# Two blocks of gated cross-attention and mixture of experts on one core: shared-network tiles inside the end of routing, and softmax sums inverted in 128 columns

### What is the reference?

```python
def attention(q, k, v):                  # both layers; 16 tiles of 128 tokens
    s = einsum('bqhd,bkhd->bhqk', q @ Wq + bq, k @ Wk + bk) / 4
    s = where(mask, s, -big)             # layer 0: causal; layer 1: by query
    return einsum('bhqk,bkhd->bqhd', softmax(s), v @ Wv + bv) @ Wo + bo

def layer0_ffn(x):                       # 16 experts, hidden 128
    wk, idx = top_k(softmax(x @ Wg.T), 2)
    z = sum_of_two_experts(x, idx, wk)   # (u * silu(g)) @ W2[e]
    return z + (us * silu(gs)) @ Ws2     # us, gs = split(x @ Ws1)

def layer1_ffn(x):                       # 8 experts, hidden 1024
    wk, idx = top_k(x @ router_w + router_b, 2)
    return sum_of_two_experts(x, idx, softmax(wk))

x = x + tanh(g_xattn[L]) * attention(layernorm(x), ctx, ctx)
x = x + tanh(g_ffn[L]) * ffn(layernorm(x))
```

### What does the change do?

The loop has four steps after the last tile where it had seven: in steps 18 and 19 the choice of several pairs' parts and the scatter of two and of three tiles' rows are done in one step. In layer 0 each of these four steps also does two tiles of the shared network; two more are done by DVE amid the tables, and six behind `slot_ok`. The down matmuls of a tile now come two tiles after its up matmuls. The tails are filled from four registers loaded at once in place of one loaded in each trip of a loop. For the softmax one matmul group puts the 16 heads' sums into 128 columns (four rows of each strip of 32 hold distinct sums, the pattern repeating), ACT copies the head outputs out of PSUM with the gate, DVE inverts 128 columns, eight matmuls spread the inverses over 256 columns, and DVE multiplies. Cut to its core:

```diff
-LAG = 7
-PEEL = (7, 10)
+LAG = 4
+PEEL = (7, 7)
+def step_is(t, *steps):
+    return isinstance(t.v, int) and t.v in steps
+def pair_at(t):
+    if not isinstance(t.v, int) or t.v < T:
+        return []
+    return [Tile(0, 2 * (t.v - T) + i) for i in range(2)]
+def rows_at(t):
+    if step_is(t, T + 2):
+        return [Tile(0, T - 5), Tile(0, T - 4)]
+    if step_is(t, T + 3):
+        return [Tile(0, T - 3), Tile(0, T - 2), Tile(0, T - 1)]
+    return [t.plus(-7)] if inside(t, -7) else []
+LEFT = [[Tile(0, q), Tile(0, q + 1)] for q in range(8, T, 2)]
...
-        def fill_tails(eng, L, first, done):
-            with eng.Fori(0, EXPERTS[L] // (1 + L)) as e:
-                after = nc.s_assert_within(eng.value_load(tail[0:1, bass.ds((1 + L) * e + first, 1)]), 0, EXPERTS[L] * REGION - P,
-                eng.dma_start(xg[L][bass.ds(after, P), :], zeros[:]).then_inc(done, 16)
+        def fill_tails(eng, L, first, n, done):
+            regs = [eng.alloc_register(f"tail{L}_{first}_{i}") for i in range(4)]
+            for e in range(first, first + n, 4):
+                eng.reg_load(regs, tail[0:1, e:e + 4])
+                for r in regs:
+                    after = nc.s_assert_within(eng.snap(r), 0, EXPERTS[L] * REGION - P,
+                    eng.dma_start(xg[L][bass.ds(after, P), :], zeros[:]).then_inc(done, 16)
... POOL
-                    if inside(t, -7):
-                        scatter(L, t.plus(-7))
+                    for i, k in enumerate(rows_at(t)):
+                        if i:
+                            low_rows(L, k)
+                        scatter(L, k)
... ACT
+            def heads_copy(L, t):
+                n = t.plus(T * L)
+                need(act, pe_pv, n.v + 1)
+                need(act, pe_o, n.v)
+                act.activation(oT, bank[4][:, 0:D], ACT.Copy, scale=tgate[:, L:L + 1]).then_inc(or_ok, 1)
+            def shared(pair):
+                for q in pair:
+                    shared_gate(q)
+                for q in pair:
+                    shared_high(q)
+                    if L == 0 and pair_at(t):
+                        shared(pair_at(t))
... DVE
+            def invert(L, t):
+                n = t.plus(T * L)
+                need(dve, or_ok, n.v + 1)
+                need(dve, pe_rs, n.v)
+                dve.reciprocal(rsum, bank[4][:, D:D + P]).then_inc(rs_ok, 1)
             def divide(L, t):
                 n = t.plus(T * L)
-                need(dve, pe_pv, n.v + 1)
-                dve.reciprocal(rsum, bank[4][:, D:2 * D]).then_inc(rs_ok, 1)
-                need(dve, rs_ok, n.v + 1)
-                need(dve, pe_o, n.v)
-                dve.scalar_tensor_tensor(out=oT, in0=bank[4][:, 0:D], scalar=tgate[:, L:L + 1], in1=rsum, op0=ALU.mult,
-                                         op1=ALU.mult).then_inc(o_ok, 1)
+                need(dve, pe_rs, n.v + 1)
+                dve.tensor_tensor(oT, bank[4][:, D:2 * D], oT, ALU.mult).then_inc(o_ok, 1)
...
                     if inside(t, -1):
-                        divide(L, t.plus(-1))
+                        invert(L, t.plus(-1))
...
                         moments(0, L, t.plus(2), loaded(t.plus(2)))
+                    if inside(t, -1):
+                        divide(L, t.plus(-1))
...
+                    if step_is(t, T + 2):
+                        choose(L, t.plus(-6), 2)
+                        choose(L, t.plus(-6), 3)
+                        logits(L, t.plus(-3))
+                        choose(L, t.plus(-4), 0)
+                        choose(L, t.plus(-4), 1)
+                    elif step_is(t, T + 3):
+                        choose(L, t.plus(-5), 2)
+                        choose(L, t.plus(-5), 3)
+                    else:
+                        route_step(L, t, even)
+                    if L == 0 and pair_at(t):
+                        shared(pair_at(t))
...
+                if L == 0:
+                    shared(LEFT[0])
                 over, skip = (rtmp[i][:, 0:nj * E].rearrange("p (j e) -> p j e", j=nj) for i in (2, 3))
...
+                weights_begin()
                 if L == 0:
-                    dve.wait_ge(xr_ok, T)
-                    weights_begin()
-                    shared(Tile(0, 0))
-                    shared(Tile(0, 1))
-                    weights_end()
...
+                    for pair in LEFT[1:]:
+                        shared(pair)
+                    for q in LEFT[-1]:
+                        shared_x(q)
+                weights_end()
+                slots_begin()
+                slots_end()
... PE
                 for c in range(GH):
                     m, a = c // 2, c % 2
-                    for part_ in range(2):
-                        out_cols = slice(part_ * D + m * P, part_ * D + (m + 1) * P)
-                        for i in range(4):
-                            w = vpad[t.par][:, (m * GH + i) * VB:(m * GH + i + 1) * VB] if part_ == 0 else onesv
-                            mm = pe.matmul(bank[4][strip(i), out_cols], w[:, a * HD:a * HD + 32], probT[i][:, c * P:(c + 1) * P],
-                                           start=(c == 0 and part_ == 0), stop=(a == 1), skip_group_check=True)
+                    for i in range(4):
+                        w = vpad[t.par][:, (m * GH + i) * VB:(m * GH + i + 1) * VB]
+                        pe.matmul(bank[4][strip(i), m * P:(m + 1) * P], w[:, a * HD:a * HD + 32], probT[i][:, c * P:(c + 1) * P],
+                                  start=(c == 0), stop=(a == 1), skip_group_check=True)
+                    for i in range(4):
+                        mm = pe.matmul(bank[4][strip(i), D:D + P], every4[:, GH - 1 - c:GH + 31 - c], probT[i][:, c * P:(c + 1) * P],
+                                       start=False, stop=(c == GH - 1), skip_group_check=True)
                 mm.then_inc(pe_pv, 1)
+            def spread_sums(L, t):
+                for m in range(KT):
+                    for i in range(4):
+                        mm = pe.matmul(bank[4][strip(i), D + m * P:D + (m + 1) * P], spread[strip(i), m * 32:(m + 1) * 32], rsum[strip(i), :],
+                                       start=(m == 0), stop=True, skip_group_check=True)
+                mm.then_inc(pe_rs, 1)
...
+                    if inside(t, -1) and inside(t, 0):
+                        need(pe, rs_ok, t.plus(T * L).v)
                     if inside(t, 1):
                         proj_v(L, t.plus(1))
+                    if inside(t, -1) and inside(t, 0):
+                        spread_sums(L, t.plus(-1))
...
+                    if L == 0 and step_is(t, T, T + 1, T + 3):
+                        shared(pair_at(t)[0])
+                    if L == 0 and step_is(t, T):
+                        shared(pair_at(t)[1])
+                    if step_is(t, T):
+                        need(pe, rs_ok, t.plus(T * L).v)
+                        spread_sums(L, t.plus(-1))
...
+                    if L == 0 and step_is(t, T + 1, T + 2, T + 3):
+                        shared(pair_at(t)[1])
...
                 if L == 0:
-                    pe.wait_ge(sws_ok, 2)
-                    pe.wait_ge(xt_ok, T)
-                    pe.wait_ge(lg_ok, T)
-                    tiles(pe, T, 2, 0, shared)
-                    shared_down(Tile(0, T - 1))
+                    for pair in LEFT:
+                        for q in pair:
+                            shared(q)
+                    for q in LEFT[-1]:
+                        shared_down(q)
```

More of the change, by code:

```diff
@@ L195, in build @@
         wat = sb("wat", [P, 4, KT, D])
-        cf = sb("cf", [P, 224 + VB])
+        cf = sb("cf", [P, 218 + 64 + 35])
         cb = sb("cb", [P, CB * P], BF16)
@@ L201, in build @@
         gates = sb("gates", [P, 4])
-        tgate = sb("tgate", [P, 4])
+        tgate = gates
         mhalf = sb("mhalf", [P, 1])
@@ L226, in build @@
         parity = cf[:, 128:130]
[L227 to L230, removed]
+        rev = (cf[:, 130:146], cf[:, 146:154])
+        starts = cf[:, 154:202]
+        region = cf[:, 202:218]
+        spread, every4 = cf[:, 218:282], cf[:, 282:317]
         identb, onesb, earlier = (cb[:, i * P:(i + 1) * P] for i in range(3))
@@ L255, in build @@
         oT = part(KT * P)
-        rsum = part(D)
+        rsum = part(P)
         rowmax = part(H).rearrange("p (i c) -> p i c", i=4)
@@ L344, in build @@
         pe_e, exp_ok, pe_pv = sem("pe_e"), sem("exp_ok"), sem("pe_pv")
-        rs_ok, o_ok, pe_o, x_ok = (sem(s) for s in ("rs_ok", "o_ok", "pe_o", "x_ok"))
+        rs_ok, pe_rs, or_ok, o_ok, pe_o, x_ok = (sem(s) for s in ("rs_ok", "pe_rs", "or_ok", "o_ok", "pe_o", "x_ok"))
         hi_ok, lo_ok = sem2("hi_ok"), sem2("lo_ok")
@@ L367, in build @@
         gate_sem = {e: sem("gate_" + e) for e in ("act", "dve", "pe", "pool", "sp")}
-        def fill_tails(eng, L, first, done):
-            with eng.Fori(0, EXPERTS[L] // (1 + L)) as e:
-                after = nc.s_assert_within(eng.value_load(tail[0:1, bass.ds((1 + L) * e + first, 1)]), 0, EXPERTS[L] * REGION - P,
```

(144 more changed lines are left out.)

### What did one profiled run look like?

The page is one execution under the profiler, slowest core; times in us unless marked ns, Lnnn a source line. Parts: engine busy times, 40 slices in busy tenths (PEclk is TensorE's granted clock), DMA queues, the critical chain, the costliest instruction groups (busy, mean ns, idle before and its releaser), DMA issues.

```text
span 965.7 us, 28888 instructions
## 1 busy us (share of the span) xinstructions
PE 752.1 (78%) x10048; PEld 619.4 (64%) x10049; DVE 596.4 (62%) x1567; ACT 385.5 (40%) x905; POOL 331.8 (34%) x371
## 2 busy tenths in 40 slices
PE   7999899896359898777777778652499999999800
PEld 4767666664248787466666556542499999999700
DVE  5658777786465567476887776874454454444433
ACT  2434444343223665154434244422344545445300
POOL 1214334344620122355555657456100000000075
PEclk9989998898579999899997788775699999999955
DMA  4242122121330465223332333221411111111044
GB/s 142 67 144 59 57 75 72 59 78 45 120 109 22 150 188 164 96 78 124 117 121 80 114 106 117 88 70 55 153 45 44 51 47 43 54 43 34 34 130 131
DMA packets 50613, 85.11 MB, mean 88 GB/s; under 512 B 7921, under 2 KB 37745, under 8 KB 50289
## 3 DMA queue, kind: packets, MB, share of 16 engines
q1 hardware_dynamic: 40304, 55.34, 18.2%
q0 software_dynamic: 9664, 28.32, 8.9%
q10 hardware_dynamic: 576, 0.52, 0.2%
HBM read 55.84 MB, written 28.31 MB: 87 GB/s over the span
## 4 chain that ended last, share of the span: by engine, by line
PE 26%; POOL 11%; issue 11%; DVE 6%; DMA 4%; ACT 1%; POOLq 0%; SPq 0%; DVEq 0%; ACTq 0%
PE bank L1438 11%; PE bank L1463 11%; POOL arena L511 3%; POOL work L591 3%; POOL xg L536 2%; POOL work L519 1%; DVE work L801 1%; DVE work L820 1%; DMA work<-in_ctxT 1%; POOL rstd L504 1%; DVE x L858 1%; PE bank L1426 1%; POOL work L525 1%; PE bank L1291 1%; DMA work<-in_slab 1%
## 5 line engine op out<-in xcount | busy, mean ns | idle before, releaser
L1438 PE MATMUL bank<-work,arena 128*128 128x128 bf16 x2496 | 198.4, 220 | 0.0
L1463 PE MATMUL bank<-arena,work 128*128 x1104 | 178.2, 273 | 2.1 <-DVE work L1154 1.2
L1438 PEld LDWEIGHTS bank<-work,arena 128*128 x2496 | 166.9, 98 | 6.1
L543 POOL DMA_DIRECT2D y<-work x44 | 31.6, 718 | 311.8 <-DVE work L1120 217.9
L504 POOL TENSOR_TENSOR rstd<-vareps,mhalf 128x1 f32<-128x1 f32 x64 | 37.6, 587 | 258.0 <-DVE vareps L784 258.0
L801 DVE TENSOR_REDUCE work<-bank 128x4 f32<-128x512 f32 x128 | 79.5, 684 | 38.4 <-PE bank L1228 20.3
L511 POOL TENSOR_TENSOR arena<-work,arena 128x384 bf16<-128x384 f32 (+3 forms) x64 | 97.5, 1531 | 0.7
L1463 PEld LDWEIGHTS bank<-arena,work 128*128 128x128 bf16 x1104 | 92.8, 98 | 7.7 <-issue 2.7
L661 ACT ACTIVATE arena<-work 128x384 bf16<-128x384 f32 (+3 forms) x64 | 50.9, 795 | 109.1 <-DMA work<-in_slab 109.1
L751 ACT ACTIVATE work<-bank,b 128x128 f32<-128x128 f32 x160 | 45.8, 369 | 110.7 <-PE bank L1438 110.7
L1154 DVE TENSOR_TENSOR work<-work 128x1024 bf16<-128x1024 f32 x40 | 49.0, 1225 | 62.1 <-ACT work L757 62.1
(11 more groups left out here) (155 smaller groups left out, 1530.4 us busy)
## 6 DMA issues: line engine op xcount, KB each, us to landing
work<-in_slab SPq DMA_DIRECT2D x32, 512.0 KB, 3.8
work<-xg SPq DMA_DIRECT2D x88, 128.0 KB, 2.0
y<-work POOLq DMA_DIRECT2D x44, 256.0 KB, 2.5
work<-in_slab SPq DMA_DIRECT2D x32, 192.0 KB, 2.4
xg<-zeros SPq DMA_DIRECT2D x36, 128.0 KB, 1.9
work<-in_ctxT SPq DMA_DIRECT2D x32, 128.0 KB, 3.3
x<-in_x SPq DMA_DIRECT2D x16, 128.0 KB, 2.5
wat<-in_wat SPq DMA_DIRECT2D x8, 256.0 KB, 4.5
```

The lines of the kernel that those rows point to most:

```text
L1438: i = pe.matmul(to, column(w, c, e, most, P), v, start=(k == 0 and q == 0), stop=(k == KT - 1 and q == 2))
L1463: i = pe.matmul(bank[6 + j.par][:, 0:D], a, column(w, c, e, most, D), start=(k == 0 and q == 0), stop=(k == nk - 1 and q == 2))
```

### How long did it take before?

| | before |
|---|---|
| median of 3 runs | 963.47 us (962.22 to 967.68) |
| profiled execution, its own time | 967.47 us |
| its span | 965.7 us |
| mean granted TensorE clock | 0.878 |
| busy: PE, DVE | 752.1 us (78%), 596.4 us (62%) |
| busy: ACT, POOL | 385.5 us (40%), 331.8 us (34%) |

### What was predicted before the run?

PE was taken as the limit behind the drain and tables, and the busier engine in the loops. From 963.5 us it took 18 (routing, shared tiles), 3 (sums) and 2 (second layer, tails): 940.5, predicted 941 us, 80% between 926 and 953.

### What happened to the run time?

The kernel now needs 7.9% more time.

The kernel with the change takes 1038.83 us (median of 10 runs, 1034.52 to 1044.11) where the kernel before takes 963.25 us (10 runs): 1.0785 times as long, with a 95% interval of 1.0745 to 1.0825. The profiled execution took 1044.43 us, its span is 1042.6 us.

The account below looks back on a forecast made before the run.

Parts of the forecast that it names:

- The softmax sums: Attention loops: reciprocal about halved, 28 us less DVE in 32 tiles, PE paying at most 0.83 us a tile; 3 us gained.
- The way to end slower: Every tile: DVE, held in order for PE's spread, delays normalising by over 0.8 us, 27 us in all; 968 us.
- the chance of 0.03 for slower: Whole kernel: probability given to ending slower, beside 0.94 for faster and 0.03 for same.
- ACT's new copy: Softmax sums in the loops: a copy on ACT comes in, listed with no time of its own.
- The end of routing and the shared tiles: First layer, drain through shared network: ten of sixteen tiles moved forward; stage ends at 296 instead of 314.4, 18 us less.
- 2 us for the second layer and the tails: Second layer's drain and the tails: together 2 us gained.
- 11 + 12.8 + 3: First layer after routing: tables with two tiles 11 us, six tiles left at 2.14 12.8 us, latency about 3 us.
- the growth of the drain in layer 0: Drain finishing routing: steps wait for tile pairs on PE, ACT and DVE; routing ends 3 us later, 266.1 to 269.
- the scatters wait for one another: Drain of the first layer: fewer steps save little, since the next scatters still wait for one another.
- 0.50 in this place: First layer's drain and tables: granted clock 0.50, PE nearly empty, busy 2.44 and 2.15 of 10 us.

### Why was the prediction wrong?

The main cause of the measured outcome, 1038.83 us against 963.25, is the place of DVE's multiply by the spread inverses. DVE takes its instructions in order. The multiply stands ahead of the second statistics and of both normalisings, and waits for eight small matmuls that PE, also in order, does only behind the turned scores, the maxima and the value projection. So DVE stood idle in every one of the 32 tiles, 89.6 us in all and up to 5.0 us at a time, and behind it PE stood for the normalised x, 82.0 us at its transposes against 57.1 before. With only this multiply moved behind the normalisings, and all the work kept, the kernel took 940.49 us, 98 us less than the kernel after. In the kernel before, where nothing is spread, moving the whole divide (the reciprocal and the multiply) to that place gave 14 to 15 us; so some 83 us at least go with the wait and the slower clock that came with it.

**The Trainium skill on such a queue.** Its page "PSUM — Partial Sum Buffer", section "Engine vs sequencer instructions", says that "ScalarE/VectorE/GpSimdE queues are strict FIFO". The trace agrees: with the multiply blocked for 4.10 us, none of DVE's statistics and choices behind it started.

**The softmax sums, forecast as 3 us gained in all: this step failed, in sign and by far in size.** They were summed as work: 28 us less of DVE against at most 0.83 us a tile of PE; the wait between the two engines stood at nothing in the sum. The work came out near that. The reciprocal took 956 ns instead of 1751, 25 us less over the kernel, and the spread 0.64 us of PE a tile. But put alone into the kernel before, the new sums cost 83 us (1048.36 us). What counted was the wait: the chain goes from DVE over PE back to DVE, and both engines reach their part of it only in their own order. The idea itself was sound: with the multiply behind the normalisings and ACT's copy behind the values the same work took 929.36 us, 27 us less than the kernel after with the old sums (956.35).

**The way to end slower, named as DVE held in order for the spread, 0.8 us a tile, 968 us: right mechanism, wrong size.** The 0.8 us were the work of the spread and not the wait for it. DVE waited 89.6 / 32 = 2.8 us a tile on average, and 4.1 to 4.3 us in the steps of the first loop looked at. That could be read from the trace of the kernel before. DVE's last step for the maxima, which PE needs for the turned scores, ended at 109.8 us. Behind it, only the reciprocal and one tile's statistics were to stand ahead of the multiply. PE's next two milestones there, the turned scores and the end of the value projection, ahead of which the spread cannot start:

```profile
110.63 1.17 PE L1243 MATMUL bank<-work 32*128 32x128 f32 x32
...
114.01 0.27 PE L1197 MATMUL bank<-bias,cb 128*128 128x256 bf16 x1
```

From 109.8 to 114.3 are 4.5 us, and 0.64 for the spread itself, against about 1 us of reciprocal and 0.8 of statistics on DVE: an estimate from these rows is some 3 us of idle DVE a tile, on the path to the normalised x, 100 us over the kernel and not 27. So the chance of 0.03 for slower had nothing under it.

**The clock made it worse.** In the first loop the kernel after and the one with the multiply moved have the same 2794 matmuls. The granted clock is 0.88 and 1.00, that is a mix of 1.2 and 2.4 GHz against 2.4 GHz throughout, and PE is busy 208.1 and 179.8 us. Of the 68 us between the two loops 28 are slower matmuls and 40 are time without any. The forecast had no term for a change of the clock. The Trainium skill, page "TensorE: Matmul & The Clock Gate", section "HAM oscillation — how this bites in real kernels", describes a loop that waits for DMA in every trip and pays a second time because the array is throttled again when its next matmuls start. These two loops, which wait for DVE, agree: 55.6 us without matmuls at clock 0.88, 15.9 us at 1.00.

**ACT's new copy: named in the forecast, but without a price.** It stood ahead of the copy of the values, and PE's query projection waited 27.4 us behind it. With the values first the kernel after took 1025.61 us, 13 us less, and with the multiply late as well 929.36 us.

**The end of routing and the shared tiles, forecast as 18 us gained, and 2 us for the second layer and the tails: right in sign, half the size.** With the old sums put back into the kernel after, it took 956.35 us, which is 10.5 us gained (4 to 17 by the interval). The shared tiles left behind the last pair's slots, where the drain ends, were sized well: from those slots to the last update 26.6 us, where 11 + 12.8 + 3 had been forecast. The mis-sized term is the growth of the drain in layer 0, the steps behind the last tile in which routing finishes: 3 us forecast, 11.3 us measured from the last tile's residual to the last pair's slots (9.2 with the old sums put back). The forecast saw that the scatters wait for one another, and missed that they also wait for ACT, whose preparing of the next rows now stands behind a pair's activations. The timeline of POOL in the kernel after:

```profile
319.66 0.66 POOL L554 TENSOR_TENSOR work<-work 128x256 bf16<-128x256 f32 x1 [6.22 <-ACT work L673]
...
330.19 0.66 POOL L554 TENSOR_TENSOR work<-work 128x256 bf16<-128x256 f32 x1 [6.83 <-ACT work L673]
```

and of ACT, which stood for PE's shared matmuls (L1427) and for DVE's shared product (L983) in front of those rows:

```profile
316.34 0.38 ACT L701 ACTIVATE work<-bank 128x256 f32<-128x256 f32 x1 [6.00 <-PE bank L1427]
...
328.42 0.75 ACT L706 ACTIVATE work<-work 128x256 bf16<-128x256 f32 x2 [5.93 <-DVE work L983]
```

The clock can have a part in it too. The 24 up matmuls of one shared tile took PE 2.72 us in the drain, and 1.50 us a little later:

```profile
313.58 2.72 PE L1427 MATMUL bank<-arena 128*128 128x128 bf16 x24
...
320.57 1.50 PE L1427 MATMUL bank<-arena 128*128 128x128 bf16 x24
```

From 310 to 320 us the granted clock was 0.55 and PE busy 8.78 of the 10 us, from 320 to 330 us they were 0.79 and 4.20 us; the forecast had seen 0.50 in this place, but had no term for it. No kernel was run in which ACT prepares the rows first, so how the 11.3 us divide is read from the trace and not shown by a run. The second layer's shorter drain and the tails filled from four registers gave nothing that can be seen: in the second layer it is 35.6 us from the last tile's residual to the first expert, and was 35.9.

### What carries over to other kernels?

When a change turns one engine's step into a hop to a second engine and back, cost the wait and not the work: find in the trace of before when the second engine will reach the new step in its own order, and when the first will reach the one that waits for it. Put the waiting step behind all that does not need it; here one multiply in another place was worth 98 us, where the shorter reciprocals saved 25 us of DVE's work. Work put into idle time also queues ahead of what the other engines still have to hand over there: behind the last slots the filled gaps gave 21.3 us, and the drain in front of them, where ACT twice stood 6 us ahead of rows that POOL waited for, grew by 11.3 us.

### What did the runs show of the hardware?

DVE's reciprocal of 128 columns takes 956 ns and of 256 columns 1751 ns, so halving its columns saves 45% and not half. PE was busy 208.1 us with the 2794 matmuls of a loop in which it had none for 55.6 us, and 179.8 us with the same matmuls where that was 15.9 us, at a granted clock of 0.88 and 1.00. Two independent parts of a change, at -10.5 us and +83 us alone, made +75.6 us together.
